# First stage: the order of ScalarE's work and the queue of its small loads

**Profile.** How to read it: one execution, slowest core, us unless ns; L and a number is a source line. 1 busy time by engine, 2 the same in 40 slices (tenths; PEclk the granted TensorE clock), 3 DMA queues, 4 the chain that set the end, 5 groups by cost and what they waited for, 6 DMA issues and landing times. The chain is left out here.

```text
span 2565.3 us, 53240 instructions
## 1 busy us (share of the span) xinstructions
PE 2347.9 (92%) x18418; PEld 1286.1 (50%) x18419; DVE 1917.7 (75%) x4030; ACT 1516.8 (59%) x3290; POOL 580.5 (23%) x845
## 2 busy tenths in 40 slices
PE   4499998999999999999999999999999883999997
PEld 2345554444444444444444444444443662788886
DVE  5777658989998999999998999999993573233332
ACT  2133323687777777777787777777778461222221
POOL 4422101121211111111111111111000266423223
PEclk9699997999999999999999999999999996999999
DMA  4167766553443443322322322323120894344443
GB/s 156 54 180 208 216 192 94 86 105 75 73 76 75 77 78 67 70 55 46 66 54 52 64 54 54 63 47 62 31 79 26 286 298 186 64 77 76 77 75 70
DMA packets 168303, 246.56 MB, mean 96 GB/s; under 512 B 52392, under 2 KB 125240, under 8 KB 162244
## 3 DMA queue, kind: packets, MB, share of 16 engines
q0 software_dynamic: 38304, 112.51, 23.8%
q1 hardware_dynamic: 122404, 120.68, 16.1%
q10 hardware_dynamic: 7380, 10.48, 1.4%
HBM read 120.19 MB, written 122.36 MB: 95 GB/s over the span
## 5 line engine op out<-in xcount | busy, mean ns | idle before, releaser
L1438 DVE TENSOR_REDUCE a_mx<-banks 128x1 f32<-128x512 f32 (+3 forms) x2560 | 1377.4, 602 | 129.2 <-PE banks L1265 61.0
L1398 ACT ACTIVATE a_p<-banks 128x512 f32<-128x512 f32 (+3 forms) x2560 | 1177.8, 540 | 331.9 <-PE banks L1280 200.9
L1361 PE MATMUL banks<-a_p,a_v 128*32 128x512 f32 (+3 forms) x5120 | 599.3, 543 | 1.0 <-ACT a_p L1398 0.5
L1265 PE MATMUL banks<-a_k,a_q 48*128 48x512 f32 (+7 forms) x1600 | 340.6, 428 | 10.0 <-ACT a_p L1398 2.6
L1280 PE MATMUL banks<-a_q,a_k 50*128 50x512 f32 (+7 forms) x1600 | 332.1, 426 | 11.4 <-ACT a_p L1398 4.4
L1265 PEld LDWEIGHTS banks<-a_k,a_q 52*128 52x128 f32 (+1 forms) x1600 | 154.7, 184 | 207.5 <-DVE a_mx L1438 163.5
L1280 PEld LDWEIGHTS banks<-a_q,a_k 54*128 54x128 f32 (+1 forms) x1600 | 152.5, 184 | 201.1 <-DVE a_mx L1438 144.9
L2130 ACT ACTIVATE e_hT<-banks 128x256 fp32r<-128x256 f32 x72 | 27.7, 384 | 308.8 <-PE banks L2056 278.9
L1265 PE MATMUL banks<-a_k,q 48*128 48x512 f32 (+7 forms) x896 | 192.7, 435 | 9.3 <-DMA a_k<-aug_rows 3.5
L2069 PE MATMUL banks<-w,e_hT 128*128 x576 | 184.8, 423 | 12.7 <-DVE e_hT L2170 12.7
L1280 PE MATMUL banks<-q,a_k 50*128 50x512 f32 (+7 forms) x896 | 186.3, 428 | 7.0 <-ACT a_p L1398 2.9
(11 more groups left out here) (265 smaller groups left out, 2546.7 us busy)
## 6 DMA issues: line engine op xcount, KB each, us to landing
expert_rows<-a_zeros POOLq DMA_DIRECT2D x132, 258.0 KB, 5.5
a_k<-ka_parts POOLq DMA_DIRECT2D x42, 256.0 KB, 6.3
e_x<-expert_rows SPq DMA_DIRECT2D x72, 129.0 KB, 2.9
expert_rows<-e_y SPq DMA_DIRECT2D x72, 128.0 KB, 2.2
qa_parts<-m_part SPq DMA_DIRECT2D x16, 512.0 KB, 4.5
ka_parts<-m_part SPq DMA_DIRECT2D x16, 512.0 KB, 4.7
va_tiles<-m_va SPq DMA_DIRECT2D x8, 1024.0 KB, 4.6
qb_parts<-m_part SPq DMA_DIRECT2D x16, 512.0 KB, 4.8
```

What stands on the lines that cost most here:

```text
L1265: ins = pe.matmul(outs[j][:, 0:w], q_op[o][part, p, qt * P:(qt + 1) * P], keys_of(r, k0)[part, kp, k0:k0 + w], start=True, stop=not diagonal)
L1361: ins = pe.matmul(ps_o[VW * h:VW * h + VW, c0:QB], v_op[o][:, kt, hk * VW:hk * VW + VW], prob[:, (n * GH + h) % NPB, c0:QB], start=(kt == ...
L1398: nc.scalar.activation(prob[:, (2 * n + j) % NPB, c0:QB], ps[(slot + j) % RING][:, c0:QB], ACT.Exp, scale=SCALE).then_inc(s_ex, 1)
L1438: v.tensor_reduce(mx[:, j, p, qt, k0 // WIDE:k0 // WIDE + 1], ps[banks[j]][:, 0:w], AX.X, ALU.max).then_inc(s_md, 1)
```

**Old kernel.**

| | before |
|---|---|
| time, median of 3 runs | 2568.95 us (2567.93 to 2569.94) |
| profiled execution, its own time | 2567.18 us |
| its span | 2565.3 us |
| granted TensorE clock, mean | 0.967 |
| TensorE busy | 2347.9 us (92%) |
| VectorE busy | 1917.7 us (75%) |
| ScalarE busy | 1516.8 us (59%) |
| GpSimd busy | 580.5 us (23%) |
| DMA, mean | 96 GB/s |

**Task.**

```python
xn = _layernorm(x, axis=-1)
# in the first layer's mixer, per feature p of 64:
steps = jax.nn.sigmoid(steps_raw)
Bu = jnp.einsum('blh,pht->blpt', x, B_mat)
S = 1.0 + steps * G_diag
alpha = steps ** 2 * A_diag / S
alpha = 1.99 * jnp.tanh(alpha / 1.99)
M = jnp.concatenate([1.0 / S, -alpha / steps, steps / S, 1.0 - alpha])
F1 = step_b * (1.0 / S_b) * Bu
F2 = step_b ** 2 * (1.0 / S_b) * Bu
_, xs = jax.lax.associative_scan(_binary_operator, (M_exp, F_mat), axis=1)
```

**Change tried.** ScalarE's ten small loads (the masks and the vectors with one feature per partition) are issued by SyncE, behind its large loads. ScalarE copies out block n+1's turned tokens before it scales block n's projection. The hyperbolic tangent moves from ahead of the first square root to behind the last one, and VectorE's two operations that need it move behind the last block's inverse.

```diff
@@ SyncE, behind its large loads
+            for dst, src in ((M["fill"], "c_fill"), (M["before_q"][0], "c_before0"), (M["before_q"][1], "c_before1"),
+                             (M["after_q"][0], "c_after0"), (M["after_q"][1], "c_after1")):
+                sp.dma_start(dst[:, :], A[src]).then_inc(M["s_masks"], 16)
+            for dst, src in ((M["cols"][:, :, 0], A["D"]), (M["cols"][:, :, 1], A["scale"]),
+                             (M["cols"][:, :, 2], A["bias"]), (M["cols"][:, :, 3], A["ln1"]),
+                             (M["ba"][:, :], A["b_qkv"][0:2 * D])):
+                vector_load(sp, dst, src.rearrange("(k p) -> p k", p=P), M["s_mid_weights"])
             sp.wait_ge(s_augr, 1)
@@ ScalarE
             nc.scalar.activation(C["e"], par[:, 0:1], ACT.Exp, scale=-1.0).then_inc(s_exp, 1)
-            for dst, src in ((M["fill"], "c_fill"), (M["before_q"][0], "c_before0"), (M["before_q"][1], "c_before1"),
-                             (M["after_q"][0], "c_after0"), (M["after_q"][1], "c_after1")):
-                act.dma_start(dst[:, :], A[src]).then_inc(M["s_masks"], 16)
-            for dst, src in ((M["cols"][:, :, 0], A["D"]), (M["cols"][:, :, 1], A["scale"]),
-                             (M["cols"][:, :, 2], A["bias"]), (M["cols"][:, :, 3], A["ln1"]),
-                             (M["ba"][:, :], A["b_qkv"][0:2 * D])):
-                vector_load(act, dst, src.rearrange("(k p) -> p k", p=P), M["s_mid_weights"])
@@ take(n), split
                     nc.scalar.activation(xnT[:, b, k, at:at + BT], tr[n % 2][k][:, :], ACT.Copy).then_inc(s_xnT, 1)
+
+            def scale(n):
                 act.wait_ge(s_bu, n + 1)
                 nc.scalar.activation(f2[:, n * BT:(n + 1) * BT], bu[n % 2][:, :], ACT.Copy,
                                      scale=C["c2"]).then_inc(s_f, 1)
 
-            act.wait_ge(s_arg, 1)
-            nc.scalar.activation(C["th"], C["z"], ACT.Tanh, scale=1.0 / 1.99).then_inc(s_exp, 1)
             deviation(0)
             deviation(1)
             act.wait_ge(s_cf, 1)
+            take(0)
             for n in range(NBLK):
                 if n + 2 < NBLK:
                     deviation(n + 2)
-                take(n)
+                if n + 3 == NBLK:
+                    act.wait_ge(s_arg, 1)
+                    nc.scalar.activation(C["th"], C["z"], ACT.Tanh, scale=1.0 / 1.99).then_inc(s_exp, 1)
+                if n + 1 < NBLK:
+                    take(n + 1)
+                scale(n)
@@ VectorE
             inverse(0)
             statistics(1)
+            for n in range(2, NBLK):
+                statistics(n)
+                inverse(n - 1)
+            inverse(NBLK - 1)
             dve.wait_ge(s_exp, 2)
             ch.did(v.tensor_scalar(pw[:, 0, 3:4], C["th"], -1.99, 1.0, ALU.mult, ALU.add))
             ch.did(v.tensor_scalar(pw[:, 0, 1:2], C["th"], -1.99, None, ALU.mult))
             ch.settle()
             dve.sem_inc(s_step, 1)
-            for n in range(2, NBLK):
-                statistics(n)
-                inverse(n - 1)
-            inverse(NBLK - 1)
```

**After the run.** The edit hardly moved the run time (-0.41%).

| | before | after |
|---|---|---|
| time, median of 7 runs each | 2567.93 us (2566.31 to 2569.94) | 2558.02 us (2555.75 to 2560.50) |
| ratio of after to before | | 0.9959 (95%: 0.9950 to 0.9968) |
| profiled execution, its own time | 2567.18 us | 2555.75 us |
| its span | 2565.3 us | 2553.9 us |
| granted TensorE clock, mean | 0.967 | 0.968 |

The kernel is faster by 0.41%, which is 10.5 us by the ratio, or 8.2 to 12.8 with the interval (the two medians differ by 9.9). ScalarE has 3.0 us more to do (2.6 of it two more table loads) and the whole is shorter all the same: the gain comes from when things are issued, not from less work.

The account below looks back on a forecast made before the run. The prediction took the first stage, whose recurrence waited for ScalarE's last scaling, to hold up everything behind it. Gains of 4 us at the start and 7.4 in the blocks sum to about 11.4; it predicted 2558.0 us, 2554.3 to 2562.5.

Parts of the forecast that it names:

- The place: First stage, before its vector recurrence at 54.04 us: savings there should come off the whole time nearly one for one.
- The start: First stage's opening: first root ready near 8.2 us, second block's tokens landing at 10.5 to 12; worth about 4 us.
- The blocks: First stage's steady part: TensorE's seven waits for ScalarE to take turned tokens, some 7.4 us in sum, close.
- The step that failed: VectorE in the first stage's blocks: it needs 3.42 us a block, which its head start covers.
- The low clock: First projection in the first stage: its 3.62 us at the low clock stays.
- The tangent's own table load: Late in the first stage's blocks: the tangent needs a table load of 1.28 us, for which ScalarE has room.
- The extra load in the next stage: Next stage's first root: needs another table load, which may hide in idle time or cost up to 1.3 us.
- The small loads behind the large ones on SyncE: SyncE's queue: the small loads wait behind the large ones and are not needed before about 95 us.

**Why the prediction was right, and where it was wrong.**

The forecast was 2558.0 us, 11 less than the 2568.95 us then known; measured were 2558.02 us, 10.5 less by the ratio to the kernel before. The forecast added up two gains, 4 us at the start and 7.4 in the blocks. These 11.4 us would give 2557.6; the forecast doesn't say what makes up the 0.4 us to 2558.0.

The main cause of the outcome is the order on ScalarE. In the kernel before, ScalarE took a block's turned tokens, waited for TensorE to project them, scaled the result, and only then took the next block's, though TensorE had them turned already; TensorE meanwhile waited for those tokens. This ring took 3.83 us a block, with 0.97 us of waiting on TensorE in it. Taking the next block's tokens ahead of the scaling breaks it: with this order alone, everything else as before, the recurrence behind the blocks began at 46.66 instead of 54.04 us, and the kernel took 2563.07 us, 5.4 less (2.8 to 7.7). With the old order put back alone into the changed kernel, the recurrence began at 50.66 us instead of 41.97 and the time was 2566.88 us, no longer clearly below the kernel before. Added one after another, first the order, then the small loads, then the tangent's move, they bring 7.38, 3.39 and 1.30 of the 12.07 us by which the recurrence begins earlier. Another sequence divides it otherwise: small loads and tangent moved without the order bring only 3.38 us, and the order on top of them 8.69.

Step by step:

- The place. The forecast said that what is saved ahead of the recurrence comes off the whole time nearly one for one. That held: 12.07 us earlier at the recurrence, 11.95 at the next stage, 11.4 at the last store in the profiled execution, and 10.5 by the ratio, whose interval of 8.2 to 12.8 holds all of these.
- The start, forecast as about 4 us. The first root was forecast for 8.2 us and was ready at 8.25. The second block's tokens were forecast for 10.5 to 12 us and landed at 10.4, just ahead of the early end of that span; its statistics began 4.78 us earlier and its turning 5.13 us earlier (16.14 against 21.27). The forecast had taken the middle of its span for the tokens, and they came at its early end: the term was too small by 1.1 us.
- The blocks, forecast as 7.4 us, the sum of TensorE's seven waits for turned tokens. These waits all closed (7.5 us to none), but from the second block's turning to the recurrence the gain was 32.77 - 25.83 = 6.94 us.
- The step that failed: the forecast held that VectorE needs 3.42 us a block and that its head start covers this. It did not. The root of the fourth block stood in ScalarE's queue behind the first scaling, which waited for the slow first projection (3.62 us). VectorE lost 1.22 us there (it had lost the same 1.22 in the kernel before), its head start was used up, and from then on its own pace, 3.33 us, set the blocks, with TensorE waiting 0.51 us in each of three. A kernel that issues the roots ahead of a scaling as well lost nothing there, and its recurrence began 1.19 us earlier, at 40.78 us.
- A gain that the forecast left out, and that hid most of this. The three new waits sum to 1.5 us, yet the blocks fell short of the forecast by only 0.5. Taking the wait of 0.97 off the old round of 3.83 us leaves 2.86; but without a wait a round of TensorE is shorter still, 2.66 us in the kernel with the early roots (turnings at 26.91 and 29.57), where a projection takes 1.88 instead of 1.99 us. The two misses of the sum, 1.1 us in the start and 0.5 in the blocks, went opposite ways.
- The low clock, given as the reason for the first projection's 3.62 us. The duration stayed as forecast. The granted clock of that stretch reads 1.00, yet the instructions are as long as at the lower level, which speaks for the forecast's reason without proving it (last section).
- The tangent's own table load, forecast to fit where it was put. It ran at 34.41 us for 1.28 us. The tokens behind it were taken from 35.81 to 36.87, before the next turning ended at 37.78; the projections before and after it ran without a wait. In the old order the same load stood in the ring and stretched one wait from 0.97 to 2.48 us: that it costs nothing is a result of the new order.
- The extra load in the next stage, forecast as 0 to 1.3 us, cost nothing. The timeline of the changed kernel, ScalarE in the next stage, shows the load well ahead of its root, with 9.90 us idle between them:

```profile
91.81 1.28 ACT L729 ACT_TABLE_LOAD   x1
102.99 0.20 ACT L729 ACTIVATE m_sd<-m_mv 128x4 f32<-128x4 f32 x1 [9.90 <-DVE m_mv L829]
```

- The small loads behind the large ones on SyncE were issued by 31.5 us and waited for by nobody ahead of the next stage, as forecast. The Trainium skill says, in DMA: Bandwidth & Descriptors under "Issuing engines are not separate DMA queues", that another issuing engine saves only the time of issuing. The trace agrees: in the kernel before, issuing them kept ScalarE for the 5.51 us between the exponential and the tangent, and with the move that time is gone. The large loads issued from 5 to 7.6 us also landed sooner, in 4.9 us at the median instead of 5.6; no run separates this from the time of issuing within the 3.39 us.

That the forecast met the median to 0.02 us is luck: the terms missed in opposite directions, and single runs of the changed kernel lie between 2555.75 and 2560.50 us.

**What to carry to other kernels.**

Where two engines wait for each other in turn, add up the links once round: if the sum is the block's period and neither engine is full, try moving one instruction ahead of the wait in the in-order queue. Here that took the block from 3.83 to 3.33 us without taking any work away. Then ask which engine's pace comes next, and whether the small operations it depends on stand behind a wait in somebody else's queue. A table load or a handful of small loads costs what waits behind it: ahead of the first result everything does, between two blocks nothing may.

**What the runs showed of the hardware that was not expected.**

The first projection of the kernel before (23.03 us) took 3.62 us for the same four products that later take 1.99. Yet the granted clock of that stretch reads 1.00, its full level of 2.4 GHz. Windows of the kernel before, TensorE: stretch, length, busy us (count), granted clock, DMA share, GB/s.

```profile
23.00:25.00 2.00, 2.00 (x5) 1.00 1.04 387
```

The instructions around it are long as well: in the kernel before the two turnings ahead of it took 1.94 and 1.97 us, the later ones 1.04 to 1.12. In the next stage of the changed kernel a turning of the same shape took 1.97 us, and there the granted clock reads 0.50. Timeline and windows of the changed kernel, TensorE, same columns:

```profile
98.14 1.97 PE L625 MATMUL banks<-ident,m_u 128*128 128x128 f32 x8 [4.10 <-DVE m_u L807]
```

```profile
98.10:99.90 1.80, 1.76 (x8) 0.50 0.00 0
```

In the kernel with the old order put back, too, record and duration go together: the projection of 3.01 us behind a wait of 2.48 us lies in a stretch where the column shows a lower level (windows of that kernel, same columns).

```profile
39.40:42.20 2.80, 2.78 (x4) 0.65 0.00 0
42.20:44.00 1.80, 1.76 (x9) 0.60 0.00 0
```

A mean of 0.65 or 0.60 is a mix of the levels 1.2 and 2.4 GHz within the stretch. So the two long turnings have the length that this case shows at the lower level, and the projection behind them is longer than the later ones by nearly the same factor (3.62 against 1.99 us). Only the record of the clock says otherwise. The Trainium skill, in TensorE: Matmul & The Clock Gate, Part 1, warns that the clock's events in a trace have been seen to be unreliable; by that, the 1.00 at 23 us doesn't rule out the lower level. That the clock was low there is likely, but not shown.

A change of ScalarE's table cost no more than the load. In the changed kernel the last root ends at 34.40 us, the load starts at 34.41, and the tangent starts at 35.70: 1.30 us in all. Timeline of the changed kernel, ScalarE:

```profile
34.20 0.20 ACT L232 ACTIVATE f_sd<-f_mv 128x4 f32<-128x4 f32 x1
34.41 1.28 ACT L254 ACT_TABLE_LOAD   x1
...
35.70 0.20 ACT L254 ACTIVATE f_cf<-f_cf 128x1 f32<-128x1 f32 x1
```

The Trainium skill gives, in ScalarE: Activation LUTs under "What ACT_TABLE_LOAD costs", about 1283 ns for the load and with a drain about 2.66 us for every switch. The load agrees; the measured switch is 1.30 us, and the measurement decides.

How much of an early gain arrives at the end can't be read from one profiled execution. With the order alone the recurrence came 7.38 us and the next stage's product by `c_mat` 7.51 us earlier, but the last store only 3.8 us earlier (2558.3 against 2562.1 us); the changed kernel's profiled execution kept 11.4 of 12.07. Behind the first stage the kernels are the same, and still the stretch from the first to the last row maximum of the attention stage lasted 1558.9 to 1562.2 us in their profiled executions; runs of the kernel before lie between 2564.42 and 2574.07 us. What moves it was not found out.
